# Part of the row gathers of a graph network replaced by column copies out of a transposed table in SBUF

**Profiler page.** The page is one execution under the profiler, slowest core; times in us unless marked ns, Lnnn a source line. Parts: engine busy times, 40 slices in busy tenths (PEclk is TensorE's granted clock), DMA queues, the critical chain, the costliest instruction groups (busy, mean ns, idle before and its releaser), DMA issues. The chain is left out here.

```text
span 16753.7 us, 144683 instructions
## 1 busy us (share of the span) xinstructions
PE 6564.9 (39%) x36852; PEld 5710.0 (34%) x36852; DVE 6802.5 (41%) x7639; ACT 2370.5 (14%) x4095; POOL 12358.2 (74%) x13058
## 2 busy tenths in 40 slices
PE   4666666665333333333311111111113333343434
PEld 4566556664222222222211111111113333333333
DVE  5555555554333333333321111111125666666665
ACT  1111111111111111111100000000002222222222
POOL 6777777776677777777777777777777777777775
PEclk7766677666666666666655555555556666666666
DMA  3333333332344444444322222222225555555552
GB/s 98 97 97 97 97 97 97 97 97 64 83 106 106 106 106 106 106 106 106 87 58 66 66 66 66 66 66 66 66 56 135 145 145 145 145 145 145 145 145 84
DMA packets 2538218, 1664.67 MB, mean 99 GB/s; under 512 B 1744493, under 2 KB 2045976, under 8 KB 2538054
## 3 DMA queue, kind: packets, MB, share of 16 engines
q1 hardware_dynamic: 1666054, 616.14, 15.0%
q0 software_dynamic: 417408, 431.46, 14.6%
q10 hardware_dynamic: 454720, 616.68, 10.3%
HBM read 919.51 MB, written 743.50 MB: 99 GB/s over the span
## 5 line engine op out<-in xcount | busy, mean ns | idle before, releaser
L307 POOL DMA_INDIRECT e_g<-table,e_idx x9408 | 8876.2, 943 | 2937.1 <-issue 2840.7
L307 POOL DMA_INDIRECT e_g<-table,e_sd x3136 | 2962.5, 945 | 1037.7 <-issue 939.3
L825 PE MATMUL e_zT<-ident,e_g 128*128 128x128 f32 x3136 | 900.2, 384 | 2541.3 <-DMA e_g<-table,e_idx 2541.3
L328 DVE TENSOR_TENSOR_SCAN e_R<-e_same,e_R,e_gT 128x512 f32<-128x512 bf16 x392 | 501.8, 1280 | 3420.7 <-PE e_gT L738 3400.2
L535 DVE TENSOR_TENSOR e_hot_low<-e_numbers,e_low 128x1024 bf16<-128x1024 f32 x784 | 956.6, 1220 | 1749.3 <-PE e_cnt L441 1731.5
L738 PE MATMUL e_gT<-ident,e_g 128*128 128x128 f32 x1568 | 385.9, 428 | 3220.8 <-DMA e_g<-table,e_idx 3220.8
L825 PEld LDWEIGHTS e_zT<-ident,e_g 128*128 128x128 f32 x3136 | 735.4, 289 | 2578.5 <-DMA e_g<-table,e_idx 2347.5
L684 DVE TENSOR_TENSOR_SCAN e_R<-e_reset,e_R,e_zW 128x512 f32<-128x512 bf16 x392 | 501.7, 1280 | 2650.3 <-PE e_zW L641 2623.1
L738 PEld LDWEIGHTS e_gT<-ident,e_g 128*128 128x128 f32 x1568 | 307.5, 224 | 3292.1 <-DMA e_g<-table,e_idx 3292.1
L460 PE MATMUL e_zT<-e_eaT,e_wpad 80*128 80x128 f32 x6272 | 1411.1, 369 | 0.0
L959 ACT COPY e_o<-e_oT 128x512 f32<-128x512 f32 x784 | 458.6, 586 | 6684.2 <-PE e_oT L950 6681.7
(11 more groups left out here) (233 smaller groups left out, 10482.2 us busy)
## 6 DMA issues: line engine op xcount, KB each, us to landing
stream<-e_o ACTq DMA_DIRECT2D x1176, 256.0 KB, 3.7
e_same<-same_d SPq DMA_DIRECT2D x1568, 128.0 KB, 3.2
stream<-e_o ACTq DMA_DIRECT2D x392, 512.0 KB
e_g<-table,e_idx POOLq DMA_INDIRECT x9408, 2.5
own_at_start<-e_zero SPq DMA_DIRECT2D x196, 512.0 KB
e_own<-own_at_start SPq DMA_DIRECT2D x784, 128.0 KB
e_eh<-in_edge_attr SPq DMA_DIRECT2D x784, 128.0 KB
maxes<-e_max ACTq DMA_DIRECT2D x196, 512.0 KB
```

The costliest lines, as they stand in the source:

```text
L307: nc.gpsimd.indirect_dma_start(g[:, j * P + half * F:j * P + (half + 1) * F], None, table, IND(ap=idx[:, half * T + j:half * T + j + 1], a ...
L825: nc.tensor.matmul(in_order(zT[q])[:, jj, :], g[par][:, j * P:(j + 1) * P], ident[:], start=True, stop=False)
```

**Starting point.**

| engine | busy us | share of the span |
|---|---|---|
| TensorE, matmuls | 6,564.9 | 39% |
| VectorE | 6,802.5 | 41% |
| ScalarE | 2,370.5 | 14% |
| GpSimd | 12,358.2 | 74% |
| the 16 DMA engines, 8,000 to 12,000 us | | 29% |
| the 16 DMA engines, 12,000 to 16,750 us | | 47% |

**Computes.**

```python
for layer in 0..3:
    h = maximum(layernorm(x), 0)
    if layer == 0:  agg = segment_sum(relu(h[src] + edge_attr_10 @ W_edge + b_edge), dst)
    if layer == 1:  agg = segment_max(relu([h[dst], h[src] - h[dst]] @ W1 + b1) @ W2 + b2, dst)
    if layer == 2:  agg = segment_sum((h @ W.T + b)[src] * out_deg[src] ** -0.5, dst)
    if layer == 3:  m = relu(h[src] + edge_attr_64)
                    agg = segment_sum(m * softmax of m over the edges of one dst, dst)
    x = x + node_part(agg, h)        # small matmuls and norms over the nodes
```

**Modification.** A buffer `wide` of 128 partitions x 12,500 floats stays in SBUF; its lower 64 partitions hold the current layer's table transposed, one column for each node. `setup` and the node stages fill it with transposes on TensorE and copies on ScalarE. A new array `where_d` holds `4 * src + FIRST` for each edge. For the last 128 edges of a half block, one gather is replaced by 128 copies of one column each (64 partitions x 4 bytes), at an address loaded into a register, on ScalarE and VectorE: in one half of the block in stages 0 and 3, in one or both (by parity) in stages 1 and 2. `PICKS` says where ScalarE's parts end and VectorE's begins. TensorE adds the copied columns to the sum in PSUM. In `edge1` the sum of the gathered and the filled rows is formed by matmuls with the identity instead of by VectorE; in `edge3` so is the difference of successive maxima, with the reset mask added before the exponential, which replaces the multiplication by the same-mask. In `edge0` the edge features take one padded matmul per column group instead of two. The order of work on each engine is written anew (`ahead_by(fn, it, par, k)` does a step for the block k ahead), and the stores move from ScalarE's queue to SyncE's. The scratch space for dynamic DMA is halved.

```diff
+COPIED = {0: (1, 1), 1: (1, 2), 2: (1, 2), 3: (1, 1)}
+PICKS = {0: ((64, 96, 96), (64, 96, 96)), 1: ((32, 64, 64), (48, 112, 160)), 2: ((64, 64, 64), (128, 128, 128)), 3: ((48, 80, 80), (48, 80, 80))}
...
+        wide = sb("wide", [P, N])
+        columns = wide[0:F, :]
+        column_bytes = columns.bitcast(U8)
...
-        def gather(g, table, idx, s):
+        def gather(g, table, idx, s, copied):
             for j in range(T):
                 for half in range(2):
-                    nc.gpsimd.indirect_dma_start(
-                        g[:, j * P + half * F:j * P + (half + 1) * F], None, table,
-                        IND(ap=idx[:, half * T + j:half * T + j + 1], axis=0)).then_inc(s, 16)
...
+                    if j < T - 1 or half >= copied:
+                        nc.gpsimd.indirect_dma_start(
+                            g[:, j * P + half * F:j * P + (half + 1) * F], None, table,
+                            IND(ap=idx[:, half * T + j:half * T + j + 1], axis=0)).then_inc(s, 16)
...
+        def pick(engine, copy, picked, names, lo, hi):
+
+            to = picked[:].bitcast(U8)
+            for k in range(lo, hi, 32):
+                _, places = nc.values_load_multi_w_load_instructions(
+                    names[0:1, k:min(k + 32, hi)], engines=(engine,), min_val=FIRST, max_val=FIRST + 4 * (N - 1),
+                    skip_runtime_bounds_check_because="they are four times the number of a node, plus FIRST")
+                for i, place in enumerate(places):
+                    half, e = divmod(k + i, TAIL)
+                    last = copy(to[half * F:(half + 1) * F, 4 * e:4 * e + 4], column_bytes[:, bass.ds(place - FIRST, 4)])
+            return last
...
+        def pick_act(picked, names, lo, hi):
+
+            return pick(mybir.EngineType.Activation, nc.scalar.copy, picked, names, lo, hi)
+
+        def pick_dve(picked, names, layer, par):
+
+            return pick(mybir.EngineType.DVE, same_values, picked, names, PICKS[layer][par][2], COPIED[layer][par] * TAIL)
...
+        def turn_tail(out, g, picked, copied, start):
+
+            if copied == 1:
+                nc.tensor.matmul(out, g[:, (T - 1) * P:T * P], ident[:], start=start, stop=False, skip_group_check=True)
+            return nc.tensor.matmul(out, ident[:], picked[:], start=start and copied == 2, stop=True, skip_group_check=True)
```

The steps of stage 1 on the engines:

```diff
+                        def begin_sum(it, par):
                             for q in range(Q):
...
+                                nc.tensor.matmul(zT[q][:], ident[:], piece(filled[par], q), start=True, stop=False,
+                                                 skip_group_check=True)
...
+                        def end_sum(it, par):
+                            pe.wait_ge(gathered[par], GOT[par] * (it + 1))
...
+                            pe.wait_ge(picked_act[par], parts_of(1, par) * (it + 1))
+                            pe.wait_ge(picked_dve[par], it + 1)
+                            turn_tail(zT[1][:, HALF - TAIL:HALF], g[par], picked[par], COP[par], False
+                                      ).then_inc(z_ready[1][par], 1)
...
+                        def step(it, par):
+                            ahead_by(relu, it, par, 0)
+                            ahead_by(pick_first, it, par, 2)
+                            ahead_by(give, it, par, 0)
+                            ahead_by(pick_second, it, par, 2)
+                            ahead_by(pick_third, it, par, 1)
+                        blocks(step, act)
...
-                            for q in range(Q):
-                                dve.wait_ge(g_turned[q][par], it + 1)
-                                nc.vector.tensor_tensor(piece(z[par], q), gT[q][:], piece(filled[par], q),
-                                                        ALU.add).then_inc(z_made[q][par], 1)
...
+                        def step(it, par):
+                            ahead_by(fill, it, par, 1)
+                            ahead_by(scan, it, par, 0)
+                            ahead_by(copies, it, par, 2)
+                        blocks(step, dve)
```

The drop of the maximum in stage 3:

```diff
+                        def drop(it, par):
...
+                                nc.tensor.matmul(step[q][:], ident16[:], piece(reset[par], q), start=True, stop=False)
+                                pe.wait_ge(maxed[q][par], it + 1)
+                                nc.tensor.matmul(step[q][:], ident[:], top_[par][:, q * HALF:(q + 1) * HALF], start=False, stop=False)
+                                nc.tensor.matmul(step[q][:], minus[:], top_[par][:, at_], start=False, stop=True
+                                                 ).then_inc(dropped[q][par], 1)
...
-                            nc.vector.tensor_tensor(step[q][:], step[q][:], top_[par][:, at_], ALU.subtract
-                                                    ).then_inc(dropped[q][par], 1)
...
-                            nc.vector.tensor_tensor(step[q][:], step[q][:], piece(same[par], q), ALU.mult
-                                                    ).then_inc(decay[q][par], 1)
```

More of the change, by code:

```diff
@@ L152, in gnn_kernel @@
         eps = sb("eps", [P, 1])
[L155 to L249, removed]
@@ L302, in load_mask, with load_tailed @@
                 sp.dma_start(buf[half * F:(half + 1) * F, :], row.partition_broadcast(F)).then_inc(s, 16)
-        def gather(g, table, idx, s):
+        def load_tailed(sp, buf, array, b, s, first):
+            for half in range(2):
+                rows = array[bass.ds(b[half], BK)]
+                cols = half * T
+                sp.dma_start(buf[:, cols:cols + 4], rows[0:HALF].rearrange("(p j) -> p j", j=4)).then_inc(s, 16)
+                sp.dma_start(buf[:, cols + 4:cols + 7], rows[HALF:BK - TAIL].rearrange("(p j) -> p j", j=3)).then_inc(s, 16)
+                if half >= first:
+                    sp.dma_start(buf[:, cols + 7:cols + 8], rows[BK - TAIL:BK].rearrange("(p o) -> p o", o=1)
+                                 ).then_inc(s, 16)
@@ new lines, in blocks, with tail_order, blank @@
+        def blocks(step, eng):
+            for b in range(-2, 2):
+                step(b // 2, b % 2)
+            with eng.Fori(1, NIT - 1) as it:
+                step(it, 0)
+                step(it, 1)
+            for b in range(NB - 2, NB + 1):
+                step(b // 2, b % 2)
+        def tail_order(t):
+            return t[:, 0:HALF - TAIL].rearrange("f (p j) -> f j p", j=3)
+        def blank(dve, g, picked, layer, s):
+            for i in range(2):
+                if COPIED[layer][i] == 1:
+                    nc.vector.memset(g[i][:, (T - 1) * P:(T - 1) * P + F], 0.0).then_inc(s, 1)
+                    nc.vector.memset(picked[i][F:P, :], 0.0).then_inc(s, 1)
@@ new lines, in blanks, with column_view @@
+        def blanks(layer):
+            return 2 * sum(c == 1 for c in COPIED[layer])
+        def turn_tail(out, g, picked, copied, start):
+            if copied == 1:
+                nc.tensor.matmul(out, g[:, (T - 1) * P:T * P], ident[:], start=start, stop=False, skip_group_check=True)
+            return nc.tensor.matmul(out, ident[:], picked[:], start=start and copied == 2, stop=True, skip_group_check=True)
+        def column_view(c, a):
+            t = columns.rearrange("f (p c i a) -> f a c i p", c=NC, i=NPR, a=2)
+            return t[:, a, bass.ds(c, 1), :, :]
@@ L362, in edge0 @@
                     "counts_read", "counts_stored"))
-                s_num = ctx.sem("e0_numbers")
+                s_num, s_blank, act_picks, dve_picks = (ctx.sem(f"e0_{n}") for n in (
+                    "numbers", "blanked", "act_picks_begun", "dve_picks_begun"))
+                names_in, picked_act, picked_dve = (ctx.pair(f"e0_{n}") for n in ("names_in", "picked_act", "picked_dve"))
+                COP, GOT = COPIED[0], got_of(0)
                 gathered = dma_pair("e0_gathered")
@@ L370, in edge0 @@
                 hot = [ctx.sem(f"e0_hot{s}") for s in range(4)]
-                begun, loading = ctx.sem("e0_gathers_begun"), ctx.sem("e0_loads_begun")
+                begun, loading, storing = (ctx.sem(f"e0_{n}_begun") for n in ("gathers", "loads", "stores"))
                 s_cntp = ctx.sem("e0_counts_read0")
@@ L402, in load @@
                             sp.sem_inc(loading, 1)
-                            load_rows(sp, ea[par], ea10, rows, ea_in[par], D10)
+                            for half in range(2):
+                                sp.dma_start(ea[par][:].rearrange("p (q h c) -> p h q c", q=Q, h=2)[:, half],
+                                             ea10[bass.ds(rows[half], BK), :].rearrange("(q p j) f -> p q (j f)", q=Q, p=P)
+                                             ).then_inc(ea_in[par], 16)
                             wait_reuse(sp, scanned[Q - 1][par], it)
@@ L409, in load, with store @@
                                          zero[:]).then_inc(s_zf, 16)
-                        rounds(sp, load)
+                        def store(it, par):
+                            for q in range(Q):
```

(144 more changed lines are left out.)

491 lines of the change are left out of this document (367 added, 124 removed).

**Forecast.** GpSimd's gather issue was taken to bound the four edge stages: 16,755 us before, less 1,223 for 980 gathers at 1.248 us, plus 60 for column draws, gives 15,590 us, range 15,470 to 16,000.

**Outcome.** Run time went down by 7.2%.

The changed kernel took 15,544.26 us (15,543.49 to 15,548.26, 4 runs) against 16,755.39 us before: 1,211 us less, a ratio of 0.9277 (95% interval 0.9261 to 0.9294). The forecast was 15,590 us.

A forecast was written before the change was run, and what follows sets the result against it.

The forecast's parts named there:

- GpSimd sets the pace at one gather per 1.248 us: Four edge stages: GpSimd's gather issue sets the length whatever VectorE and ScalarE do; 980 gathers fewer save 1,223 us.
- the sums and the drop in PSUM: Edge stages: matmuls replacing VectorE's sum and drop are off the path and save nothing by themselves.
- The 60 us for drawing the columns: Setup and three node stages: column draws add 60 us, from 40 chunks with two ScalarE copies near 0.7 us each.
- The price of a copy: ScalarE in edge stages: 112 copies take 11 us a block; 5 us stay for register loads, 45 ns each.
- The way to a slower kernel: Four edge stages: copy with register load costs 0.216 us, ScalarE needs 21.6 to 26.3 us a block, about 19,400 us; slower 0.11.
- a little of the gain might be lost in stage 1: Stage 1, the tightest for ScalarE: a little of the gain expected lost in bad cases, no size given.

**Why the prediction was right.**

The main cause of the 1,211 us is that GpSimd issues 980 gathers fewer, each worth 1.248 us, in four stages whose length is the number of gathers times that pitch. With the 980 gathers issued again into a buffer that nothing reads, and all else as in the change, the kernel took 16,771.0 us, against 15,544.3 with the change and 16,755.4 before: 1,226.7 us for 980 gathers, 1.252 us each.

- That GpSimd sets the pace at one gather per 1.248 us, whatever the other engines do, held for this change. In 2,000 us it issued 1,603 gathers before and after, while ScalarE's busy share in stage 1 went from 11% (222.88 us in 2,000) to 73% (1,461 us). It holds only while the others' work fits the block: with every copy made twice GpSimd waited, and the kernel took 22,660.5 us.
- That the sums and the drop in PSUM are off the path and save nothing by themselves held. With the new order and the PSUM sums but all 16 gathers and no copies the kernel took 16,766.6 us, 10 us more than the kernel before measured beside it (16,756.2). With the drop of the maximum in stage 3 put back on VectorE, and the load of the same-mask behind the stores in SyncE's queue, it took 15,546.1 us, 2 us more than the change. (With that load in front of the stores it took 15,945.5, by waits in that queue.) Putting back stage 1's sum on VectorE beside the copies was not tried.
- The 60 us for drawing the columns were the mis-sized term. The forecast added them for drawing the table's columns into SBUF in setup and three node stages. All that lies outside the gathers grew by 9.3 us between the traces: 11.8 us more ahead of the first gather, 2.5 less in the rest. A draw takes about 1.26 us, more than the 0.7 assumed; 80 of them keep ScalarE busy for 100.7 us. But in the node stages that time does not add to the end: each of the three gaps between edge stages holds some 25 us of draws, and they changed by +6.1, -5.7 and +1.4 us. The sum charged the draws' busy time as if it stood on the path. With 9 us in place of 60 it gives 15,541, 3 us below the measured time, where the forecast was 46 us above it. No run leaves out the draws alone, so what part of the 9 is theirs stays open.
- The price of a copy was well judged on ScalarE. About 100 ns for the copy was forecast, and 45 ns was all that a register might cost. In the run with every copy made twice, where the copies set the pace, 32 of them with their register loads took 4.02 us: 126 ns each, 98 for the copy and 27.5 for the register. With 112 copies a block in stage 1, 126 ns make 14.1 us, which with 2 us of other work fit 18.1. On VectorE, whose copies the forecast did not price, it was 117 ns; that the 32 to 96 of them a block fitted there as well had not been worked out, and was luck.
- The way to a slower kernel, a copy at 0.216 us, did not come about, because that figure is a duration and not a pitch. A copy does last 190 ns in the trace, but the next starts 95 ns after it. Had a copy cost 0.216 us, doubling them would have given 35,700 us; it gave 22,660.5.
- That a little of the gain might be lost in stage 1 did not show in the time. TensorE waited 1.81 us for copies in the block looked at, but the stage's gathers lasted 3,547.5 us, 1.248 us each as before, and 3,547.2 us with all copies left out. Without any copies the kernel took 15,541.0 us (15,537.65 to 15,541.94), 3 us less than the change (15,543.49 to 15,548.26): with 75,264 copies on ScalarE and 50,176 on VectorE went 0.02% of the time.

The Trainium skill's page "ScalarE: Activation LUTs", section "What ACT_TABLE_LOAD costs", gives 186 ns + 0.833 ns an element for an activation without pointer operands and an overlap of about 93 ns between neighbours; by it, as an estimate and if a copy follows the rule of an activation, a copy of four elements would start every 96 ns, and the trace agrees with 95 ns.

**What to carry to other kernels.**

When one engine's count of instructions sets the length of a stage, give some of them to idle engines in another form, and price that form by start-to-start times, not by the duration of one; then check that price times count fits a block. Costs that are added outside the pacing engine's stretch are charged by the gap they lengthen, not by the busy time they add. When part of a change is undone to test it, look where its waits went: here a mask's load that had to wait longer stood in front of stores in the same queue and cost 401 us, which looked like a full engine until the queue's own timeline was read.

**What the runs showed of the hardware.**

A register that addresses an operand added 27 ns on ScalarE and 40 ns on VectorE to the copy itself, in batches of 32 behind one another (gaps of 0.88 and 1.29 us before a batch). The gap does not go by the number of registers: before a batch of 16 behind one of 32 it was 0.23 to 0.33 us on VectorE, and on ScalarE 48 copies ran in 4.80 us without one that the view shows. That part of the loading runs beside the copies ahead of it would explain this; no run tests it.

VectorE's column copies left the gathers alone: in stage 2 VectorE's busy share rose from 13% (256.60 us in 2,000) to 55% (1,104.18 us), and GpSimd issued 1,603 gathers in the stretch both times (the row before, then the row after: stretch, busy time and number of instructions of TensorE's matmuls and weight loads, VectorE, ScalarE and GpSimd, TensorE's granted clock, the DMA engines' share, GB/s):

```profile
9000.00:11000.00 2000.00, 365.03 (x1609) 328.65 (x1610) 256.60 (x201) 116.78 (x200) 1511.79 (x1603) 0.54 0.28 66
8500.00:10500.00 2000.00, 503.27 (x1995) 389.56 (x1993) 1104.18 (x10815) 1160.83 (x10802) 1511.69 (x1603) 0.53 0.30 70
```

The Trainium skill's page "SBUF — State Buffer", section "Who interferes with whom", says that `tensor_scalar`, the form used here, can enter, on certain conditions, a mode that locks GpSimd out of a shared port. These copies of four bytes show no sign of it in the gathers' pace; whether they enter that mode no run shows.

In stage 3 TensorE's granted clock, a mean between its levels of 1.2 and 2.4 GHz (0.5 and 1.0), was 0.67 before and 0.85 after, as its busy time in 2,000 us went from 795 to 1,339 us with the matmuls of the drop. With the drop back on VectorE and the mask's load kept late it was 0.64, and the time was the same: TensorE's clock in this stage did not matter to the end.
